# Attention: part of the softmax denominators summed on VectorE, and expert weights cast in place

## What was changed

In steps 4 to 7 the products with ones are left out. VectorE adds the exponentials of steps 4 and 5, and of steps 6 and 7, one head at a time, in eight additions of 128x512 per unit, and TensorE multiplies each of the two sums by ones (at steps 8 and 10). `pt` has four buffers in place of three, and the exponentials of steps 8 to 11 wait for the sums that read the buffers which they overwrite. The cast weights lie over the raw ones, so that a load waits for the store of the unit before; loads are issued at the start of a unit and stores within the same unit.

```diff
@@ -1853,7 +1854,11 @@
     DIAGS = sum(j >= qc * TT for qc, j in STEPS)
     LAST_PIECES, TURN_STEP, FRONT = 8, 9, 12
     LAG = 2
-    PT = LAG + 1
+    PT = LAG + 2
+    PAIR_STEPS = [(TT, TT + 1), (TT + 2, TT + 3)]
+    SUM_HEADS = {TT + 2: [(0, 0), (0, 1)], TT + 3: [(0, 2), (0, 3)], TT + 4: [(1, 0), (1, 1)], TT + 5: [(1, 2), (1, 3)]}
+    TOTAL_AT = {TT + 4: 0, TT + 6: 1}
+    SUMS = len(PAIR_STEPS)
     ST = 3
     DIVIDE_CHUNKS = 4
     CHUNK = TB // DIVIDE_CHUNKS
@@ -1864,7 +1869,7 @@
         mx.add_slot(b)
         qp, kp, vv = mx.qp, mx.kp, mx.vv
         pt = b.sb("pt", [P, PT, HG, TB])
-        last_at = b.next_at() - 2 * TT * C * 4
+        last_at = b.next_at() - 2 * TT * C * 4 - HG * TB * 4
         num_sb, den_sb = b.sb("num_sb", [P, QC, TB]), b.sb("den_sb", [P, QC, TB])
         ones = b.sb("ones", [P, HD])
         st = [b.psum(f"st{s}", [P, TB]) for s in range(ST)]
@@ -1878,6 +1883,8 @@
         o_stored = [b.sem(f"o_stored{s}") for s in range(QC)]
         narrow = NarrowWeights(nc, b, a)
         PER_UNIT = len(narrow.pieces) // UNITS
+        pair_sum = b.sb("pair_sum", [P, HG, TB])
+        summed, totalled = b.sem("summed"), b.sem("totalled")
         out = Outcome(b, src, dst, o_out, o_stored, ow, mx, st[0], last_at, ((UNITS - 2) * NS, (UNITS - 1) * NS))
         banks = [num, mx.bank[0]], [den, mx.bank[1]], [mx.bank[2], st[0]], [st[1], st[2]]
         expert_sync, expert_gpsimd, expert_scalar, expert_tensor, expert_vector = experts(
@@ -1922,6 +1929,8 @@
                 sp.wait_ge(stored, NB * TT // 2 * DMA)
             ow.load(sp, a)
             for u in range(UNITS):
+                for n in range(PER_UNIT):
+                    narrow.load(sp, u * PER_UNIT + n)
                 if u + 2 < UNITS:
                     at_least(sp, pv_done, u * NS)
                     mx.load(sp, u + 2)
@@ -1929,9 +1938,7 @@
                     out.load(sp, 0, pv_done)
                     out.load(sp, 1, pv_done)
                 for n in range(PER_UNIT):
-                    if u:
-                        narrow.store(sp, (u - 1) * PER_UNIT + n)
-                    narrow.load(sp, u * PER_UNIT + n)
+                    narrow.store(sp, u * PER_UNIT + n)
                 if u:
                     store(u - 1, 1)
                 if u + 1 < UNITS:
@@ -1940,8 +1947,6 @@
                     sp.wait_ge(pv_done, out.later_free)
                     out.ln.load(sp, 0)
                     out.ln.load(sp, 1)
-                    for n in range(PER_UNIT):
-                        narrow.store(sp, u * PER_UNIT + n)
                 store(u, 0)
             store(UNITS - 1, 1)
             sp.wait_ge(pv_done, UNITS * NS)
@@ -1981,6 +1986,9 @@
         @block.scalar
         def _(act):
             def copy_out(u, qc):
+                if u == 0 and qc == 0:
+                    for stored in mx.v_stored:
+                        act.wait_ge(stored, NB * TT // 2 * DMA)
                 act.wait_ge(pv_done, u * NS + ENDS[qc] + 1)
                 at_least(act, o_stored[qc], u * DMA)
                 act.activation(den_sb[:, qc, :], den[:, :], ACT.Copy).then_inc(copied, 1)
@@ -1989,7 +1997,9 @@
             def exps(u, s):
                 off = diag(s) or 0
 
-                at_least(act, pv_done, u * NS + s - LAG)
+                at_least(act, pv_done, u * NS + s - PT + 1)
+                if s >= 2 * TT:
+                    act.wait_ge(summed, (u * SUMS + (s - 2 * TT) // 2 + 1) * HG)
                 for h in range(HG):
                     act.wait_ge(scores_done, (u * NS + s) * HG + h + 1)
                     act.activation(pt[:, s % PT, h, off:TB], st[(s * HG + h) % ST][:, off:TB], ACT.Exp,
@@ -2039,11 +2049,20 @@
                     mx.wait_v(pe, u)
                 first, last = kt == 0, s in ENDS
                 for total, lhs in ((num, None), (den, ones)):
+                    if lhs is not None and TT <= s < 2 * TT:
+                        continue
                     for h in range(HG):
                         rows = slice(h * HD, (h + 1) * HD)
                         mm = pe.matmul(total[rows, off:TB], vv[u % SLOTS][:, kt, rows] if lhs is None else lhs[:, :],
                                        pt[:, s % PT, h, off:TB], start=first, stop=last, skip_group_check=True)
                 mm.then_inc(pv_done, 1)
+
+            def total_pair(u, n):
+
+                pe.wait_ge(summed, (u * SUMS + n + 1) * HG)
+                for h in range(HG):
+                    mm = pe.matmul(den[h * HD:(h + 1) * HD, :], ones[:, :], pair_sum[:, h, :], start=n == 0, stop=False, skip_group_check=True)
+                mm.then_inc(totalled, 1)
 
             pe.wait_ge(ones_small_set, 1)
             for g in range(UNITS * NS):
@@ -2054,6 +2073,8 @@
                 scores(u, s)
                 if g >= LAG:
                     pv(*place(g - LAG))
+                if s in TOTAL_AT:
+                    total_pair(u, TOTAL_AT[s])
                 if s == TURN_STEP and u + 1 < UNITS:
                     mx.turn(pe, u + 1)
             for g in range(UNITS * NS - LAG, UNITS * NS):
@@ -2064,6 +2085,13 @@
 
         @block.vector
         def _(dve):
+            def add_pair(u, n, h):
+                first, second = PAIR_STEPS[n]
+                dve.wait_ge(exp_done, (u * NS + second) * HG + h + 1)
+                at_least(dve, totalled, u * SUMS + n)
+                dve.tensor_tensor(pair_sum[:, h, :], pt[:, first % PT, h, :], pt[:, second % PT, h, :], ALU.add)\
+                    .then_inc(summed, 1)
+
             def invert(u, qc, chunk):
                 cols = slice(chunk * CHUNK, (chunk + 1) * CHUNK)
                 dve.wait_ge(copied, (u * QC + qc + 1) * 2)
@@ -2074,8 +2102,13 @@
 
             for g in range(UNITS * NS):
                 u, s = place(g)
+                heads = iter(SUM_HEADS.get(s, ()))
                 for of, n in pieces_at(u, s):
                     mx.top(dve, of, n)
+                    for pair, h in itertools.islice(heads, 1 if s < 2 * TT else 0):
+                        add_pair(u, pair, h)
+                for pair, h in heads:
+                    add_pair(u, pair, h)
                 if s == LAST_PIECES and u + 1 < UNITS:
                     mx.join(dve, u + 1)
                 if s == TURN_STEP and u + 1 < UNITS:
@@ -2138,8 +2171,12 @@
         self.gu = nc.dram_tensor("expert_gu_bf", [EXPERTS, P, 2, KT * INNER], BF16, kind="Internal").ap()
         self.d = nc.dram_tensor("expert_d_bf", [EXPERTS, P, NM * C], BF16, kind="Internal").ap()
         self.a = a
-        self.raw = [b.sb(f"raw{s}", [P, NM * C]) for s in range(self.BUFFERS)]
-        self.cast = [b.sb(f"cast{s}", [P, NM * C], BF16) for s in range(self.BUFFERS)]
+        homes = []
+        self.raw = []
+        for s in range(self.BUFFERS):
+            homes.append(b.next_at())
+            self.raw.append(b.sb(f"raw{s}", [P, NM * C]))
+        self.cast = [b.overlay(f"cast{s}", [P, NM * C], homes[s], BF16) for s in range(self.BUFFERS)]
         self.loaded = [b.sem(f"loaded{s}") for s in range(self.BUFFERS)]
         self.stored = [b.sem(f"stored{s}") for s in range(self.BUFFERS)]
         self.narrowed = b.sem("narrowed")
@@ -2149,7 +2186,7 @@
 
     def load(self, sp, n):
         e, g = self.pieces[n]
-        sp.wait_ge(self.narrowed, n - self.BUFFERS + 1) if n >= self.BUFFERS else None
+        at_least(sp, self.stored[n % self.BUFFERS], n // self.BUFFERS * DMA)
         source = self.a["expert_gu"][e][:, g].rearrange("p k n -> p (k n)") if g < 2 \
             else self.a["expert_d"][e].rearrange("p m n -> p (m n)")
         sp.dma_start(self.raw[n % self.BUFFERS][:, 0:self.cols(n)], source).then_inc(self.loaded[n % self.BUFFERS], DMA)
@@ -2157,7 +2194,6 @@
     def narrow(self, pool, n):
         s = n % self.BUFFERS
         pool.wait_ge(self.loaded[s], (n // self.BUFFERS + 1) * DMA)
-        at_least(pool, self.stored[s], (n // self.BUFFERS) * DMA)
         pool.tensor_copy(self.cast[s][:, 0:self.cols(n)], self.raw[s][:, 0:self.cols(n)]).then_inc(self.narrowed, 1)
 
     def store(self, sp, n):
```

More of the change, by code:

```diff
@@ L1 @@
+import itertools
 import math
```

## The computation

```python
# attention: 2 sequences of 1024 tokens, 16 heads of 32 (scores in float32)
scores = jnp.einsum('bhqd,bhkd->bhqk', q, k) / np.sqrt(D)
causal = jnp.tril(jnp.ones((t, t), dtype=bool))
scores = jnp.where(causal, scores, -jnp.inf)
attn = jax.nn.softmax(scores, axis=-1)
out = jnp.einsum('bhqk,bhkd->bqhd', attn, v).reshape(b, t, c)
...
# experts: 8 experts of inner width 352, weights rounded to bf16
wg = w_gate.astype(jnp.bfloat16)
wu = w_up.astype(jnp.bfloat16)
wd = w_down.astype(jnp.bfloat16)
```

## The kernel as it stood

| what | before |
|---|---|
| time, median of three runs | 1537.37 us |
| the profiled execution, its own time | 1535.67 us |
| its span | 1534.0 us |
| mean granted clock of TensorE | 0.989 |
| busy over the span: TensorE, VectorE, ScalarE, GpSimd | 96%, 64%, 40%, 31% |
| attention, 920 to 1254 us of the span: TensorE busy | 314.42 of 334.00 us |
| the same stretch: VectorE, ScalarE, GpSimd busy | 239.06, 179.08, 79.09 us |

### Its profile

One profiled execution on the slowest core, in us unless ns is written; L12 is line 12 of the kernel. 1 busy time (PEld: TensorE's weight loads), 2 busy tenths in 40 slices (PEclk: granted clock), 3 DMA queues, 4 the chain that ended last, 5 costly groups with the idle time before them and its releaser, 6 DMA issues. The chain is left out here.

```text
span 1534.0 us, 22521 instructions
## 1 busy us (share of the span) xinstructions
PE 1470.8 (96%) x7681; PEld 1074.1 (70%) x7696; DVE 982.2 (64%) x1895; ACT 611.9 (40%) x1079; POOL 478.7 (31%) x393
## 2 busy tenths in 40 slices
PE   7999989999999999999999999999999999999997
PEld 5788778788888888888888774444444457776554
DVE  6888987854545554454233666777787557667664
ACT  4343355622421441243111124555554546432554
POOL 0233433302430440242152231211222337003773
PEclk9999999999999999999999989999999999999999
DMA  5111347503320430334255685665656445853336
GB/s 207 40 70 64 145 156 246 195 14 130 97 74 21 157 96 27 103 99 148 82 187 188 205 248 145 192 190 151 162 175 212 149 152 216 306 202 131 104 101 237
DMA packets 105229, 223.40 MB, mean 146 GB/s; under 512 B 9328, under 2 KB 35312, under 8 KB 104240
## 3 DMA queue, kind: packets, MB, share of 16 engines
q1 hardware_dynamic: 101392, 211.96, 42.3%
q0 software_dynamic: 3744, 10.23, 2.2%
HBM read 157.54 MB, written 64.36 MB: 145 GB/s over the span
## 5 line engine op out<-in xcount | busy, mean ns | idle before, releaser
L1995 ACT ACTIVATE at_pt<-at_st 128x512 f32<-128x512 f32 (+3 forms) x384 | 163.7, 498 | 147.7 <-PE at_st L2025 146.8
L958 POOL TENSOR_TENSOR ff_w_lo<-ff_raw,ff_w_hi 128x1024 fp32r<-128x1024 f32 x64 | 155.7, 2433 | 206.7 <-ACT ff_w_hi L988 206.7
L115 PE MATMUL op_bank<-ff_x_hi,ff_w_lo 128*128 128x512 f32 x512 | 200.0, 391 | 0.5 <-issue 0.5
L116 PE MATMUL op_bank<-ff_x_lo,ff_w_hi 128*128 128x512 f32 x512 | 200.0, 391 | 0.0
L117 PE MATMUL op_bank<-ff_x_hi,ff_w_hi 128*128 128x512 f32 x512 | 199.9, 390 | 0.0
L1225 DVE TENSOR_TENSOR ff_h_lo<-ff_hf,ff_h_hi 128x512 f32 (+1 forms) x64 | 148.7, 2323 | 53.8 <-ACT ff_h_hi L1113 53.5
L1370 DVE CUSTOM_DVE_ANT_0 mx_mx<-mx_mx,mx_mask 128x128 f32<-128x128 f32 (+2 forms) x200 | 101.6, 518 | 21.1 <-PE mx_mx L1358 20.2
L988 ACT ACTIVATE ff_w_hi<-ff_raw 128x1024 fp32r<-128x1024 f32 x64 | 67.8, 1061 | 118.5 <-PE op_bank L117 116.2
L2025 PE MATMUL at_st<-mx_qp,mx_kp 98*128 98x512 f32 (+3 forms) x288 | 103.0, 390 | 12.4 <-ACT at_pt L1995 9.2
L115 PEld LDWEIGHTS op_bank<-ff_x_hi,ff_w_lo 128*128 128x128 f32 x512 | 96.4, 188 | 20.9 <-issue 0.9
L117 PEld LDWEIGHTS op_bank<-ff_x_hi,ff_w_hi 128*128 128x128 f32 x512 | 96.5, 189 | 20.4
(11 more groups left out here) (465 smaller groups left out, 3340.7 us busy)
## 6 DMA issues: line engine op xcount, KB each, us to landing
ff_raw<-in_Wug SPq DMA_DIRECT2D x64, 512.0 KB, 3.6
at_raw<-in_expert_gu SPq DMA_DIRECT2D x16, 704.0 KB, 12.3
mx_qp<-q_hi SPq DMA_DIRECT2D x12, 512.0 KB, 6.5
mx_kp<-k_hi SPq DMA_DIRECT2D x12, 512.0 KB, 11.1
at_raw<-in_expert_d SPq DMA_DIRECT2D x8, 768.0 KB, 13.9
expert_gu_bf<-at_cast SPq DMA_DIRECT2D x16, 352.0 KB, 10.9
ex_e_gu<-expert_gu_bf SPq DMA_DIRECT2D x8, 704.0 KB, 8.2
tm_ln_res<-in_x SPq DMA_DIRECT2D x4, 1024.0 KB, 5.4
```

The source lines that it names most:

```text
L115: pe.matmul(out, cut_l(ll), cut_r(rh), start=first, stop=False, **kw)
L116: pe.matmul(out, cut_l(lh), cut_r(rl), start=False, stop=False, **kw)
L958: pool.tensor_tensor(w[j][1][:, :, :, :], raw[:, j], f32(w[j][0][:, :, :, :]), ALU.subtract)\
L1995: act.activation(pt[:, s % PT, h, off:TB], st[(s * HG + h) % ST][:, off:TB], ACT.Exp, scale=SCALE).then_inc(exp_done, 1)
```

## Forecast, written ahead of the run

TensorE was taken to bound the attention: 1.8 us per unit relieved, less 0.8 us given back through VectorE, leaves 1.0 us per unit, 8 us in all, so 1529.5 us, range 1522 to 1537.

## Timing with the edit

The kernel now needs 0.51% more time.

| what | before | after |
|---|---|---|
| time, median of 8 runs each, side by side | 1537.93 us | 1546.49 us |
| ratio after to before | | 1.0051, 95% interval 1.004 to 1.0062 |
| profiled execution, its own time | 1535.67 us | 1542.18 us |
| its span; mean granted clock | 1534.0 us; 0.989 | 1540.3 us; 0.989 |

What follows compares the result with a forecast made beforehand.

Steps and rivals of the forecast that it cites:

- What TensorE is relieved of: Attention: two of four product groups with ones go per unit, 2 x 0.9 = 1.8 us, 14 us over eight units.
- what VectorE gives back: Steps 6 to 11: VectorE falls behind with the additions and TensorE waits, costing 0.8 us per unit of the saving.
- steps 10 and 11 win part of it back: End of each unit: after VectorE's backlog, these steps recover only part of the lost time; no separate size given.
- the exponentials and pieces of step 10 as waiting: Step 10: these, like TensorE's pieces at step 8, wait for VectorE; counted within the 0.8 us per unit.
- The count of VectorE's busy time: Per unit: VectorE would be busy 37.4 us in a unit that should shrink to 39.2 us.
- the additions at 5.5 us: VectorE, per unit: eight 128x512 additions, priced by the nearest row, a 128x512 multiplication of 0.69 us.
- The weights and the deeper buffer: Weights' new order and deeper `pt`: should move nothing, as loads are issued earlier and stores have most of a unit.
- The way to a slower kernel: Step 9: additions' backlog delays negated maxima over 2 us more per unit, net loss 0.5 us, 1541 us; slower 0.12.

## Afterwards

### Why the forecast of a faster kernel was wrong

The attention runs through eight units of 12 steps each, and a middle unit of the kernel before takes 42.35 us. Between the scores of a step TensorE forms pieces, blocks of plain scores of the next units whose row maxima VectorE takes and, at step 9, negates. The prediction had TensorE relieved of 1.8 us per unit, VectorE giving back 0.8 us of it, and 1529.5 us. Measured were 1546.49 against 1537.93 us. Two things made the kernel slower. VectorE's additions gave back more than the saving. And the idle time that they put at one spot of each unit brought TensorE's clock down, which is most of the 0.5%.

**What TensorE is relieved of** was right. With additions of an eighth of their width, and every wait and product kept, a middle unit took 40.55 us in place of 42.35, and the kernel 1525.33 us.

**The step that failed is what VectorE gives back.** Not 0.8 but 2.0 us per unit went back without any change of the clock: with useless score products put into TensorE's idle time at step 10, so that the clock held, a unit took 42.53 us, 40.55 plus 1.98. It was lost in three places, read from the distance of one step's products to the next.

- The saving of step 5 (0.86 us) was lost at step 8, where a piece of TensorE waited 0.60 us for maxima that VectorE formed behind the additions.
- That of step 7 (0.86 us) was lost at step 10. There a piece waits for the negated maxima, and VectorE formed their low part 0.88 us after ScalarE's high part in place of 0.03 us, as the second pair's additions stood in front of it.
- Of that of step 4, 0.28 us was lost.

The prediction had steps 10 and 11 win part of it back. They won next to nothing: the next distance grew by 0.78 us for a new product of 0.88, and the ones behind it are unchanged.

The prediction did name the exponentials and pieces of step 10 as waiting. The exponentials did wait, 1.04 us, but in a middle unit they did not hold TensorE: in the third unit they ran from 1034.28 us, and the scores that needed the first of them started only at 1035.89 us, behind another piece. In the last unit, in which no maxima are negated, they did hold it, for 2.13 us.

The price was too low in part because a wait was overlooked that the diff has in one line. The second pair's additions write the only sum buffer, so they wait 0.81 us for TensorE's product of the first sum, which stood behind that step's other products. With only the products of the two sums moved ahead of their steps' other products, a unit without a fall of the clock took 41.70 us in place of 42.53, and the kernel 1535.73 us, ratio 0.9977 (0.9965 to 0.999) to the kernel before: from a loss of 0.5% to a gain of 0.2%. The other 1.15 us (41.70 less 40.55) stayed, which is by itself more than the 0.8 us forecast.

**The count of VectorE's busy time** could not have told this. VectorE was never full: it is busy 38.0 us in a unit that could have lasted 40.6, and what matters is where in the unit an addition ends. The forecast count, 37.4 us, came near in part by luck, as two errors pulled against each other. It took a stretch of 41.00 us, with 31.8 us of VectorE, for a whole unit, which has 33.1 us, and so had the unit shrink to 39.2 in place of 40.6 us. And it put the additions at 5.5 us, where they raised the busy time by 4.9 us.

**The term that was not in the sum at all is TensorE's clock, and it is the main cause of the slowdown as measured.** With TensorE idle 1.09 and 0.53 us at step 10, its granted clock fell from 2.4 to 1.2 GHz for about 3.4 us behind it in five middle units and the last, where the kernel before had two such falls. A fall cost about 1.5 us in the kernel before and 1.7 us in the changed one. When useless repetitions of scores filled both gaps, the falls in units 0 to 5 were gone and the kernel took 1539.60 us, 2.3 us over the kernel before in place of 8.6. Its ratio was 1.0011 (0.9996 to 1.0026) in place of 1.0051: 0.4 of the 0.5%. The median of the mean granted clock over ten executions each went from 0.985 to 0.989, and that of the kernel before, beside it, is 0.989. Filling only the first gap down to 0.39 us left the falls and 1545.32 us. So this idle time is needed for the falls. Alone it does not decide them: in the first unit the same gaps stood without a fall. In the changed kernel the falls of units 1 to 5 came 44.4 us apart, hardly more than the 43.9 to 44.3 us of such a unit, and whether the length of a unit helps to bring each of them on was not tested. The Trainium skill, in "TensorE: Matmul & The Clock Gate", section "A second HAM failure mode: psum-queue depth-cycling", tells of a kernel in which short idle times between groups of matmuls let the clock swing between its half and its full rate; this trace agrees, with gaps of 1.09 and 0.53 us. The prediction's rows had a clock of 1.00 for a middle unit, and a fall behind step 10 of another unit stood in the same trace of the kernel before (windows: length, busy time of TensorE, its weight load, VectorE, ScalarE and GpSimd, granted clock, DMA share, GB/s):

```profile
1163.50:1167.50 4.00, 3.21 (x23) 1.52 (x15) 2.39 (x9) 1.52 (x5) 2.64 (x3) 1.00 0.05 14
1167.50:1171.50 4.00, 4.00 (x19) 1.18 (x20) 2.85 (x7) 0.09 (x1) 0.63 (x1) 0.57 0.06 24
```

TensorE is busy 3.21 of 4.00 us in step 10, and the clock is at half behind it. The change put more idle time into step 10, where the clock already fell now and then.

**The units add up.** Between the profiled executions the attention grew by 7.3 us: units 1 to 5 by 6.0 us (4.9 us by the falls, five in place of two, and 1.1 us by what stays with the clock held, 0.2 us per unit), unit 7 by 2.3 us (a fall, and additions that waited 1.35 us for the first sum, with exponentials that waited 1.56 us for additions), unit 6 by 0.6 us, and unit 0 shrank by 1.5 us. It shrank because the clock of the kernel before stood at half until 925.6 us in that execution. It is not shown that the change has a part in this: with narrow additions, and all else of the change in place, the clock stood at half until 924.7 us. The whole span grew by only 6.3 us, as the attention also began 2.0 us earlier and what follows it took 0.9 us longer.

**The weights and the deeper buffer** were forecast to move nothing, and moved nothing that shows: with them alone the kernel took 1539.24 us, ratio 1.001 (0.9998 to 1.0021).

**The way to a slower kernel** that the prediction gave with 1541 us was a backlog of additions that delays the negated maxima by over 2 us per unit. It was the right place with another size. They were 0.85 us late, which with the 0.86 us lost at step 8 and the 0.28 us of step 4 is the whole 2.0 us, and a net loss of 0.2 us per unit in place of 0.5. The fall of the clock behind this wait was left out.

### What to carry to other kernels

Work moved from the bounding engine to one with free time has to be placed, not only summed: look at each step for what the other engine must finish before the next one may start, and at who has to read a single buffer before it is written again, and put that read first. Where the profile of the kernel before shows TensorE's clock falling now and then behind one spot, reckon with a fall in every round when idle time is added at that spot, as it came here in five of six units, and not only with the length of the idle time.

### What the runs showed of the hardware that was not expected

- The clock fell behind short idle times: 1.09 and 0.53 us in the changed kernel, and 0.39 and 0.53 us with the first one partly filled, each time in all of units 1 to 5. With 0.17 us left it fell in none of them, in the one execution profiled. It is no certain rule: in the first unit of the changed kernel the same gaps of 1.09 and 0.53 us were there and the clock held, and the kernel before, with 0.24 and 0.53 us, had falls behind two of six such steps. What picks the units is open. With all of units 1 to 5 hit, the falls came 44.4 us apart, in the changed kernel and in the one with the first gap partly filled, while a unit took 43.9 to 44.3 us.
- A fall does not show in TensorE's busy time, which reads 1.00 of 1.00 us while the clock is at half; it shows in the granted clock of a short window and in a product group of 1.94 in place of 1.06 us.
- Two additions took 1.66 us beside a mask of GpSimd that took 1.15 us; apart from it two took 1.29 us, and masks of the same size 0.64 us. The Trainium skill, in "GPSIMD Engine Reference", section "8. Key points", has the interfaces to SBUF shared between GpSimd and VectorE, with contention for VectorE's instructions with two SBUF inputs; the additions are such, and this trace agrees with it. What it costs in all was not measured apart.
